# Tile 0's rows of one table fetched one by one from SyncE's queue, and a ninth table picked for 384 columns instead of 512

**Trace summary.** How to read it: one execution, slowest core, us unless ns; L and a number is a source line. 1 busy time by engine, 2 the same in 40 slices (tenths; PEclk the granted TensorE clock), 3 DMA queues, 4 the chain that set the end, 5 groups by cost and what they waited for, 6 DMA issues and landing times.

```text
span 112.1 us, 2472 instructions
## 1 busy us (share of the span) xinstructions
PE 101.4 (90%) x995; PEld 70.3 (63%) x995; DVE 74.1 (66%) x193; ACT 42.2 (38%) x100; POOL 63.2 (56%) x72
## 2 busy tenths in 40 slices
PE   4979999999999999999979996993999679999791
PEld 4724455454545445455469676992899569996770
DVE  5499999999999999999200692089303953069401
ACT  4000859050506030406050990298106960195110
POOL 2487677767776777777777777777776000000000
PEclk9999999999999999999999999999999999999999
DMA  1999969573837399922112221222212000000000
GB/s 42 244 311 401 376 168 227 93 282 98 254 50 282 80 263 380 332 54 60 57 47 53 54 63 47 53 57 61 54 47 61 18 0 0 6 0 0 6 0 1
DMA packets 6796, 13.12 MB, mean 117 GB/s; under 512 B 1904, under 2 KB 4080, under 8 KB 6784
## 3 DMA queue, kind: packets, MB, share of 16 engines
q1 hardware_dynamic: 4560, 8.56, 23.4%
q0 software_dynamic: 2080, 4.26, 14.6%
q10 hardware_dynamic: 144, 0.13, 0.5%
HBM read 12.95 MB, written 0.00 MB: 116 GB/s over the span
## 4 chain that ended last, share of the span: by engine, by line
PE 68%; DVE 13%; ACT 12%; DMA 3%; issue 2%; DVEq 0%; ACTq 0%
PE pZ L263 14%; PE pZ L286 14%; PE pZ L268 14%; PE pZ L258 12%; ACT zT L455 8%; DVE zT L420 6%; PE pG L336 5%; PE pT L241 4%; DMA ids_all<-ids_small 3%; PE pT L315 3%; DVE hot L409 2%; ACT vec L455 2%; DVE zT L418 2%; DVE zT L423 2%; PE pH L305 2%
## 5 line engine op out<-in xcount | busy, mean ns | idle before, releaser
L227 POOL DMA_INDIRECT rows<-tbl,idx x65 | 62.4, 959 | 22.3 <-issue 19.5
L409 DVE TENSOR_SCALAR hot<-ids_all,row_s 128x512 bf16<-128x512 int16 x80 | 26.0, 394 | 1.7 <-DMA ids_all<-ids_small 1.7
L455 ACT ACTIVATE vec<-pZ 128x512 f32<-128x512 f32 (+1 forms) x9 | 11.5, 1278 | 37.6 <-PE pZ L268 37.6
L455 ACT ACTIVATE zT<-pZ 30x96 f32<-30x96 f32 x64 | 15.5, 242 | 21.4 <-PE pZ L286 20.5
L418 DVE COPY_PREDICATED zT<-take_s,pZ 32x96 f32<-32x96 int32 x16 | 4.2, 263 | 23.8 <-ACT zT L455 23.4
L263 PE MATMUL pZ<-hot,rest 128*128 128x512 bf16 x72 | 17.0, 379 | 0.7 <-DVE rest L398 0.7
L286 PE MATMUL pZ<-vec 128*64 128x54 f32 x512 | 15.8, 223 | 1.8 <-DVE zT L423 1.0
L258 PE MATMUL pZ<-hot,raw 128*128 128x512 bf16 x72 | 17.3, 379 | 0.0
L268 PE MATMUL pZ<-hot,low 128*128 128x512 bf16 x72 | 17.0, 379 | 0.0
L286 PEld LDWEIGHTS pZ<-vec 128*64 128x64 f32 x512 | 15.3, 138 | 2.4 <-ACT vec L455 1.2
L420 DVE COPY_PREDICATED zT<-take_s,pZ 30x96 f32<-30x96 int32 x48 | 12.5, 260 | 0.9
(11 more groups left out here) (37 smaller groups left out, 50.8 us busy)
## 6 DMA issues: line engine op xcount, KB each, us to landing
raw<-small SPq DMA_DIRECT2D x9, 512.0 KB, 4.1
ids_all<-ids_small SPq DMA_DIRECT2D x9, 128.0 KB, 4.9
rows<-tbl,idx POOLq DMA_INDIRECT x65, 2.7
w1z_s<-w1z SPq DMA_DIRECT2D x1, 768.0 KB, 5.4
w_s<-w SPq DMA_DIRECT2D x1, 512.0 KB, 6.3
raw<-small SPq DMA_DIRECT2D x1, 384.0 KB, 3.9
dnT<-dense SPq DMA_DIRECT2D x1, 256.0 KB, 6.1
w1d_s<-w1d SPq DMA_DIRECT2D x1, 256.0 KB, 4.7
```

The source lines that it names most:

```text
L227: pool.indirect_dma_start(rows[:, t, f, :], None, tables[f], bass.IndirectOffsetOnAxis(ap=idx[:, t, f:f + 1], axis=0)).then_inc(got[t][c], 16)
L409: dve.tensor_scalar(hot[:, n % RING, :], ids_all[:, o, :], row_s[:, k:k + 1], None, ALU.is_equal).then_inc(hot_done, 1)
L455: return act.activation(to, of, ACT.Copy)
```

**Timings so far.**

| | before |
|---|---|
| median of three runs | 113.94 us |
| the profiled execution | 113.86 us |
| its span in the trace | 112.1 us |
| PE (matmuls) busy | 101.4 us, 90% |
| DVE busy | 74.1 us, 66% |
| ACT busy | 42.2 us, 38% |
| POOL busy | 63.2 us, 56% |
| chain that ended last: PE, DVE, ACT | 68%, 13%, 12% |

**Computes.**

```python
e = jnp.stack([tbl_0[ids[:, 0]], ..., tbl_25[ids[:, 25]]], axis=1)
T = jnp.concatenate([r_dense[:, None, :], e], axis=1)      # 512 x 27 x 128
Z = jnp.einsum('bnd,bmd->bnm', T, T)
iu0, iu1 = jnp.triu_indices(27, k=1)
h = jnp.concatenate([Z[:, iu0, iu1], r_dense], axis=1)     # 512 x 479
h = jnp.maximum(h @ W_top1 + b_top1, 0.0)                  # 512
h = jnp.maximum(h @ W_top2 + b_top2, 0.0)                  # 256
y = h @ W_top3
```

**Change tried.** One more small table, the ninth, is treated as the tenth was: picked for tiles 1 to 3 alone, after `dots(0)`, into `pH`. Its rows of tile 0 are gathered by GpSimd. So that GpSimd's 65 gathers stay 65, tile 0's 128 rows of the last large table come from SyncE: it loads the indices into registers, 16 at a time, and issues one DMA for each row; 32 after the loads of table 3, and 16 after those of each of tables 4 to 9. These rows' chunk `(0, 4)` moves to the end of the turns ahead of `dots(0)`, and tile 1's turns come one table earlier.

```diff
+SPLIT = 2
-FIELDS = [list(range(t > 0, NL + 1)) for t in range(NT)]
-SIZES = [[4, 4, 4, 4, 1], [4, 4, 4, 4], [4, 4, 4, 4], [4, 4, 4, 3, 1]]
+FIELDS = [list(range(SPLIT if t else 0, NL + SPLIT)) for t in range(NT)]
+SIZES = [[4, 4, 4, 4, 2], [4, 4, 4, 4], [4, 4, 4, 4], [4, 4, 4, 3, 1]]
+TURNS = [(0, 0), (0, 1), (0, 2), (0, 3), (1, 0), (1, 1), (1, 2), (1, 3), (0, 4)]
+TURNS += [(t, c) for t in range(2, NT) for c in range(len(CHUNKS[t]))]
+LOADED = 16
...
+            if o == NH - 2:
+                return pH[:, :, :].rearrange("p a b -> p (a b)")
...
-            first = [(0, c) for c in range(len(CHUNKS[0])) if min(c + 1, 4) == o]
-            return first + [(1, c) for c in range(len(CHUNKS[1])) if min(NH - 4 + (c + 1) // 2, NH - 2) == o]
+            first = [(0, c) for c in range(4) if c + 1 == o]
+            second = [(1, c) for c in range(len(CHUNKS[1])) if min(NH - 5 + (c + 1) // 2, NH - 3) == o]
+            return first + second + ([(0, 4)] if o == NH - 3 else [])
...
+            def fetch(first):
+                _, at = nc.values_load_multi_w_load_instructions(
+                    own_idx[:, first:first + LOADED], engines=[mybir.EngineType.SP], min_val=0,
+                    max_val=tables[NL + SPLIT - 1].shape[0] - 1,
+                    skip_runtime_bounds_check_because="ids index this table in the reference")
+                for i in range(LOADED):
+                    p = first + i
+                    sp.dma_start(rows[p:p + 1, 0, NL + SPLIT - 1, :],
+                                 tables[NL + SPLIT - 1][bass.ds(at[i], 1), :]).then_inc(own_got, 16)
...
                 sp.dma_start(raw[:, o % RAW, :, :], small[o]).then_inc(raw_in[o % RAW], 16)
                 if o == 1:
                     sp.dma_start(dnT[:, :], dense).then_inc(dense_in, 16)
+                if o == 2:
+                    sp.dma_start(own_idx[:, :], own_ids).then_inc(own_ids_in, 16)
+                if o == 3:
+                    sp.wait_ge(own_ids_in, 16)
+                    fetch(0)
+                    fetch(LOADED)
+                if o >= RAW:
+                    fetch((o - 2) * LOADED)
...
-                pe.wait_ge(got[t][c], 16 * len(CHUNKS[t][c]))
+                if (t, c) == (0, 4):
+                    pe.wait_ge(got[t][c], 16 * (len(CHUNKS[t][c]) - 1))
+
+                    pe.wait_ge(own_got, 16 * P)
+                else:
+                    pe.wait_ge(got[t][c], 16 * len(CHUNKS[t][c]))
...
-            for o in range(NH - 1):
+            for o in range(NH - SPLIT):
                 pick_rows(o, 0, B)
                 for t, c in behind(o):
                     turn(t, c)
             dots(0)
-            pick_rows(NH - 1, P, B)
+            for o in range(NH - SPLIT, NH):
+                pick_rows(o, P, B)
...
-            act.wait_ge(picked, NH * HR)
-            keep_pick(NH - 1, 1, NT)
+            for o in range(NH - SPLIT, NH):
+                act.wait_ge(picked, (o + 1) * HR)
+                keep_pick(o, 1, NT)
```

More of the change, by code:

```diff
@@ L75, in fold, with build @@
     return odd, third, where
-def build(nc, ids, ids_small, take, dense, small, tables, w1z, w1d, w2, b2, w3, out):
+def build(nc, ids, own_ids, ids_small, take, dense, small, tables, w1z, w1d, w2, b2, w3, out):
     with ExitStack() as ctx:
@@ L87, in sem @@
             return ctx.enter_context(nc.semaphore(name))
-        idx = sb("idx", [P, NT, NL + 1], I32)
+        own_idx = sb("own_idx", [1, P], I32)
+        idx = sb("idx", [P, NT, NL + SPLIT], I32)
         ids_all = sb("ids_all", [P, NH, B], I16)
@@ L92, in build @@
         ident = sb("ident", [P, P])
-        rows = sb("rows", [P, NT, NL + 1, D])
+        rows = sb("rows", [P, NT, NL + SPLIT, D])
         raw = sb("raw", [P, RAW, HR, D])
@@ L134, in build @@
         ids_in = sem("ids_in")
+        own_ids_in = sem("own_ids_in")
+        own_got = sem("own_got")
         ids_all_in = [sem(f"ids_all_in{o}") for o in range(NH)]
@@ L171, in turn_of @@
         def turn_of(t, c):
-            return sum(len(CHUNKS[u]) for u in range(t)) + c
+            return TURNS.index((t, c))
         def turned_of(t):
-            return turn_of(t, len(CHUNKS[t]))
+            return max(turn_of(t, c) for c in range(len(CHUNKS[t]))) + 1
         def behind(o):
-            first = [(0, c) for c in range(len(CHUNKS[0])) if min(c + 1, 4) == o]
-            return first + [(1, c) for c in range(len(CHUNKS[1])) if min(NH - 4 + (c + 1) // 2, NH - 2) == o]
+            first = [(0, c) for c in range(4) if c + 1 == o]
+            second = [(1, c) for c in range(len(CHUNKS[1])) if min(NH - 5 + (c + 1) // 2, NH - 3) == o]
+            return first + second + ([(0, 4)] if o == NH - 3 else [])
         def filling(t):
@@ L226, in _ @@
                     for f in fields:
+                        if t == 0 and f == NL + SPLIT - 1:
+                            continue
                         pool.indirect_dma_start(
@@ L244, in pick_rows @@
             def pick_rows(o, a, b):
-                if 4 <= o < NH - 1:
+                if 4 <= o < NH - SPLIT:
                     pe.wait_ge(pick_kept, o - 3)
@@ L276, in dots @@
                     pe.wait_ge(dense_kept, 1)
-                    pe.wait_ge(pick_kept, NH - 1)
+                    pe.wait_ge(pick_kept, NH - SPLIT)
                 else:
@@ L299, in layer1_dense @@
                     pe.wait_ge(dense_in, 16)
+                    pe.wait_ge(pick_kept, NH - 1)
                 elif t < NT - 1:
@@ L459, in keep @@
                 act.wait_ge(turned, n + 1)
-                s, w = NH - 3 + CHUNKS[t][c][0], len(CHUNKS[t][c])
+                s, w = NH - 2 - SPLIT + CHUNKS[t][c][0], len(CHUNKS[t][c])
                 copy(vec[:, t, :, s:s + w],
@@ L542 @@
     tables = small[2:] + large + small[:2]
-    gathered = small[NH - 1:] + large
+    gathered = small[NH - SPLIT:] + large
     vector = [NV - 1] + [tables.index(f) for f in range(NF)]
@@ L562 @@
     arrays = {
-        "ids": np.ascontiguousarray(x["ids"][:, gathered].reshape(P, NT, NL + 1)[paired]),
+        "ids": np.ascontiguousarray(x["ids"][:, gathered].reshape(P, NT, NL + SPLIT)[paired]),
+        "own_ids": np.ascontiguousarray(x["ids"][:, gathered[-1]].reshape(P, NT)[paired, 0])[None],
         "ids_small": np.ascontiguousarray(
@@ L581 @@
     out = nc.dram_tensor("out", (B, 1), F32, kind="ExternalOutput").ap()
-    build(nc, ap["ids"], ap["ids_small"], ap["take"], ap["dense"], [ap["small"][o] for o in range(NH)],
+    build(nc, ap["ids"], ap["own_ids"], ap["ids_small"], ap["take"], ap["dense"], [ap["small"][o] for o in range(NH)],
           [ap[f"tbl_{f}"] for f in gathered], ap["w1z"], ap["w1d"],
```

**Effect.** Slower: a run takes 25.5% more time than it did.

The changed kernel takes 144.71 us (median of four runs) against 113.85 us. Two of the four runs (142.26 and 143.92 us) were in the chip's faster state, two (145.5 and 146.87 us) in a slower one, and the ratio goes by the fast ones: 1.2554 times as long, with a 95% interval of 1.2476 to 1.2632, which makes about 142.9 us. The profiled execution took 142.26 us, with a span of 140.5 us against 112.1 us.

The account below looks back on a forecast made before the run. TensorE's table picks bound the kernel before the first dot products; SyncE's row issues would delay these by 13.6 us. With 2.9 us behind them that made 130.4 us, plus 2.6 us guessed for register loads: 133 us, range 115 to 143 us.

Parts of the forecast that it names:

- a round of sixteen rows and two loads: On SyncE ahead of the first dot products: 18 issues at 0.43 us take 7.7 us, against 5.2 us for a pick.
- the last row sets the start of the first dot products: Last row lands at about 70 us, so the first dot products start at 71 us instead of 57.42 us.
- the pick moved behind `dots(0)`: Ninth table's pick, moved behind the first dot products: about 2.9 us of the 5.2 us saved come back there.
- the price of a row: SyncE's issue of one row: about 0.43 us, as the cost was said not to follow the transfer's size.
- the register loads: SyncE's loads of row indices into registers: 2.6 us added by guess, since no profile row prices them.
- SyncE's train: First 32 rows from about 8 us to 22 us, then six rounds of 7.7 us, ending at 68 us.
- The strongest rival: On SyncE: a row's issue under 0.25 us fits into the picks, about 112.6 us; faster by over 1% had chance 0.13.
- The gain that was set against the loss: On TensorE: one pick fewer ahead of the first dot products, about 1.3 us gained by TensorE alone.

**Why the prediction was right in direction and too low in size.**

**The cause.** The change fetches 128 rows one at a time from SyncE's queue, and that queue can't issue them as fast as TensorE picks tables: a round of sixteen rows and the two loads of a table took 8.9 us, the pick of a table 5.2 us. SyncE issued the last row at 79.0 us; `dots(0)`, the first tile's dot products, which needs it, began at 81.67 us instead of 57.42 us, and the kernel took 1.2554 times as long. With the same restructured picks and GpSimd gathering these rows, the time was that of the kernel before (1.0017, interval 0.9986 to 1.0049). With the table loads moved to ScalarE's queue, so that only the wait for the rows was left, it was still 1.2357: TensorE had its picks done at 51.5 us and stood still for 24.27 us. With the 128 transfers kept but their addresses constant, so that no register is loaded or worked out, the train ended at 55.1 us and the kernel took 117.75 to 121.02 us.

**What the prediction had right.** It said that a round of sixteen rows and two loads is longer than the pick of a table, and that the last row sets the start of the first dot products. Both were seen. It put the pick moved behind `dots(0)` at 2.9 us net; without the clock's share, the stretch between the end of `dots(0)` and the start of `dots(1)` grew from 6.8 us to 9.6 us, 2.8 us.

**What came out by luck: the price of a row.** The prediction argued that the time for which an issue holds the queue doesn't follow the size of the transfer, so that a single row of 512 bytes costs about 0.43 us like a load of half a megabyte. Rows came every 0.41 us, but not for that reason: a row's issue held the queue for only 0.228 us, against 0.42 us for a table's load of 512 KB in the same kernel, and the rest of the 0.41 us went to the two register instructions that work out the address and to the gaps. With constant addresses an issue held the queue for 0.252 us and rows came every 0.294 us.

**The step that failed: the register loads and the start in the sum of SyncE's train.** The forecast was 133 us with an upper bound of 143 us; the ratio makes about 142.9 us, and the median of the four runs was 144.71 us. All loads of registers were put at 2.6 us, called a guess. One load of 16 registers took 1.16 us, about 1.4 us with the gaps around it, and there are eight of them: some 11 us. The train also started at 11.1 us instead of 8 us, because the indices' own load took 4.82 us to land and the first register load stands behind it. The rows themselves, at 0.41 us instead of 0.43 us, were some 3 us cheaper than forecast. So the last row went out at 79 us, where the forecast without register loads had the rounds end at 68 us: 3 us from the start, 11 us from the loads, less 3 us for the rows. Of these 11 us the guess had covered 2.6 us, so the train was 8.4 us longer than forecast.

The Trainium skill, "DMA: Bandwidth & Descriptors", section "Latency and other measured facts", gives a floor of about 600 ns for a `tensor_load`, the instruction that fills registers. The trace doesn't contradict it: 1.16 us for 16 registers lies above that floor.

**A term that was not in the sum: the clock.** TensorE waited 16.20 us with its granted clock falling to 0.50, and the 128 matmuls of `dots(0)` took 5.42 us instead of 3.94 us. That is 1.5 us on top of the wait. With the 8.4 us of the train it accounts for about the 9.9 us between 133 us and 142.9 us.

**The strongest rival** was that if a row's issue takes under 0.25 us, the rows fit into the picks, nothing waits for SyncE, and the time is about 112.6 us. Its condition came true, 0.228 us, and its outcome did not, because it took the issue's hold on the queue for the whole price of a row, as the forecast did. Even with constant addresses a row cost 0.294 us, the six rounds took 35.0 us (5.8 us each, against a pick of 5.2 us), and TensorE waited 5.50 us for the last row.

**The gain that was set against the loss** (about 1.3 us less on TensorE) didn't show up when it was measured by itself. With GpSimd gathering the rows the time was that of the kernel before; in the execution traced, `dots(0)` started 1.7 us earlier and `dots(1)` 1.1 us later, because the transposes of tile 1, now one table earlier, waited 2.21 us for GpSimd's gather. That kernel has one gather more than the changed one. With 65 gathers again and the tables loaded from ScalarE's queue, TensorE came to the wait for the rows at 52.1 us (51.49 + 0.60) without having waited for a gather; what the moved pick would bring with the rows free of charge and no gather more wasn't tried.

**What to carry to other kernels.**

Price many small transfers by what their queue's engine does for each (address, issue, gap), times their number, and lay that train beside the work it must keep pace with. The bytes set little of it here: a row of 512 bytes came every 0.41 us, and a load of 512 KB held the queue for 0.42 us. Taken together, 64 KB in 128 rows took 62.5 us, register loads included, on a queue that had nothing else to do meanwhile. Ask also what stands behind such a train in the same queue: when the rows were fetched but not used, the last table and the weights still came late and the runs took 1.17 to 1.20 times as long. And before a piece of work is moved to free the engine that seems to bound, check the next supplier: here, with one gather more, TensorE got a pick ahead only to wait 2.21 us for GpSimd's gathers.

**What the runs showed of the hardware that was not expected.**

- A row's issue with its address in registers held SyncE's queue for 0.228 us, less than the 0.35 to 0.43 us of the larger transfers in the kernel before, but rows came only every 0.41 us. With constant addresses an issue held it for 0.252 us (median) and rows came every 0.294 us. In both, the time for which the issues held the queue understates what a row cost.
- One load of 16 registers from SBUF took 1.16 us, as long as the work of about three rows.
- After a wait of 16.20 us the granted clock was still low for part of `dots(0)`, whose 128 matmuls took 5.42 us instead of 3.94 us. With the table loads moved to ScalarE's queue the wait was 24.27 us and the same matmuls took 5.76 us: eight microseconds more of waiting went with only 0.34 us more of slow matmuls.
